# Two expert stages of one kernel: the turned weights of the first are stored and loaded again by the second

**Profile.** The page is one execution under the profiler, slowest core; times in us unless marked ns, Lnnn a source line. Parts: engine busy times, 40 slices in busy tenths (PEclk is TensorE's granted clock), DMA queues, the critical chain, the costliest instruction groups (busy, mean ns, idle before and its releaser), DMA issues. The chain is left out here.

```text
span 7918.7 us, 133994 instructions
## 1 busy us (share of the span) xinstructions
PE 7587.4 (96%) x40402; PEld 6141.2 (78%) x40403; DVE 3935.5 (50%) x8613; ACT 2454.7 (31%) x4431; POOL 1196.4 (15%) x1486
## 2 busy tenths in 40 slices
PE   5999999999999996999979999899999999999998
PEld 2888888888888875888867777688888888888886
DVE  9444544454454445676752222345444444454454
ACT  0223332333233223444442222233323333233232
POOL 0111111111111110000000000022232222222322
PEclk9999999999999998999989999899999999999999
DMA  4344443444444432111122222344343434344442
GB/s 160 111 114 117 130 127 111 117 123 124 124 126 124 121 82 76 51 48 50 48 85 99 111 111 111 139 140 157 132 151 137 155 135 146 138 158 144 139 157 81
DMA packets 281609, 932.99 MB, mean 118 GB/s; under 512 B 20545, under 2 KB 21057, under 8 KB 277184
## 3 DMA queue, kind: packets, MB, share of 16 engines
q1 hardware_dynamic: 166736, 537.17, 18.8%
q0 software_dynamic: 95904, 343.98, 15.5%
q10 hardware_dynamic: 18896, 50.86, 1.7%
HBM read 731.14 MB, written 222.82 MB: 120 GB/s over the span
## 5 line engine op out<-in xcount | busy, mean ns | idle before, releaser
L834 DVE TENSOR_TENSOR m_x_lo<-m_ps_x,m_x_hi 128x1024 fp32r<-128x1024 f32 x268 | 328.3, 1225 | 1396.2 <-ACT m_x_hi L777 1396.2
L75 PE MATMUL m_ps_u<-m_w_hi,m_x_hi 128*128 128x512 f32 x2112 | 893.2, 423 | 13.4 <-issue 13.4
L75 PE MATMUL m_ps_g<-m_w_hi,m_x_hi 128*128 128x512 f32 x2112 | 894.3, 423 | 6.1 <-DVE m_x_lo L834 6.1
L75 PE MATMUL m_ps_o<-m_w_hi,m_m_hi 128*128 128x512 f32 x2112 | 876.8, 415 | 5.7 <-issue 5.7
L77 PE MATMUL m_ps_g<-m_w_hi,m_x_lo 128*128 128x512 f32 x2112 | 836.6, 396 | 0.0
L76 PE MATMUL m_ps_g<-m_w_lo,m_x_hi 128*128 128x512 f32 x2112 | 835.9, 396 | 0.0
L76 PE MATMUL m_ps_o<-m_w_lo,m_m_hi 128*128 128x512 f32 x2112 | 835.7, 396 | 0.0
L77 PE MATMUL m_ps_o<-m_w_hi,m_m_lo 128*128 128x512 f32 x2112 | 835.0, 395 | 0.0
L77 PE MATMUL m_ps_u<-m_w_hi,m_x_lo 128*128 128x512 f32 x2112 | 834.6, 395 | 0.0
L76 PE MATMUL m_ps_u<-m_w_lo,m_x_hi 128*128 128x512 f32 x2112 | 834.4, 395 | 0.0
L847 DVE TENSOR_TENSOR m_mid<-m_silu,m_ps_u 128x512 f32<-128x512 f32 x266 | 182.8, 687 | 872.0 <-ACT m_silu L798 872.0
(11 more groups left out here) (269 smaller groups left out, 15096.5 us busy)
## 6 DMA issues: line engine op xcount, KB each, us to landing
m_gate_nat<-n_L_ffn_gate_weight_dram SPq DMA_DIRECT2D x64, 2048.0 KB, 8.1
m_up_nat<-in_L_ffn_up_weight_dram SPq DMA_DIRECT2D x64, 2048.0 KB, 7.6
m_down_nat<-n_L_ffn_down_weight_dram SPq DMA_DIRECT2D x64, 2048.0 KB, 8.9
attention_weights<-s_prob_t ACTq DMA_DIRECT2D x128, 256.0 KB, 2.1
v_prob_t<-attention_weights SPq DMA_DIRECT2D x32, 1024.0 KB, 4.8
s_xt<-after_first_moe SPq DMA_DIRECT2D x32, 512.0 KB, 3.5
v_xt<-after_first_moe SPq DMA_DIRECT2D x32, 512.0 KB, 5.8
v_res<-after_first_moe SPq DMA_DIRECT2D x32, 512.0 KB, 5.5
```

Of the source, the lines that this page charges most:

```text
L75: nc.tensor.matmul(out, x_hi, w_hi, start=start, stop=False)
L834: nc.vector.tensor_tensor(x_lo[t.par][:], ps_x[:], x_hi[t.par][:].bitcast(F32), ALU.subtract).then_inc(xlo_done, 1)
```

**Starting point.**

| what | us |
|---|---|
| median time of 3 runs | 7925.98 |
| the profiled execution, its own time | 7920.49 |
| its span in the profile | 7918.7 |
| TensorE busy (matmul) | 7587.4 (96%) |
| VectorE busy | 3935.5 (50%) |
| ScalarE busy | 2454.7 (31%) |
| GpSimd busy | 1196.4 (15%) |
| TensorE busy in 1000 to 2000 us (stage one) | 990.43 |
| TensorE busy in 6500 to 7500 us (stage two) | 986.25 |
| normalization of one tile on VectorE, in the timeline from 6001.29 to 6006.11 | 4.82 |

**Reference program.**

```python
x = x + 0.5 * _L0_ffn_ref(_layernorm(x), gate_w, up_w, down_w, topk_idx, topk_w)   # stage one
x = x + _L0_attn_ref(_layernorm(x), wq, wk, wv, wo, inv_freq)                       # attention
x = x + 0.5 * _L0_ffn_ref(_layernorm(x), gate_w, up_w, down_w, topk_idx, topk_w)   # stage two
# _L0_ffn_ref: tokens sorted by expert (4096 tokens, 4 of 32 experts each, D = 1024, I = 512), then
g = ragged_dot(xs, swapaxes(gate_weight, 1, 2), group_sizes)   # gate_weight, up_weight: E, I, D
u = ragged_dot(xs, swapaxes(up_weight, 1, 2), group_sizes)
o = ragged_dot(silu(g) * u, swapaxes(down_weight, 1, 2), group_sizes)   # down_weight: E, D, I
y = zeros.at[tok_sorted].add(o * flat_weight[:, None])
```

**Patch.**

`moe` becomes two functions. In `first_moe`, ScalarE copies every turned bank from PSUM into one of two SBUF buffers (`keep`, two banks each) ahead of the rounding, and the sync queue writes each full buffer (512 KB) to a new tensor in HBM, between the loads of the next natural weights. In `second_moe` there are no turns of weights: the sync queue loads 8 banks at a time (2 MB) already turned into `stage`, ScalarE rounds and VectorE subtracts from there. Scaling and adding of the result rows in stage two is one instruction of VectorE, with the old rows fetched earlier by GpSimd. The waits of TensorE on weight counts by expert are gone: it waits for `down_w_ready`, which VectorE raises once a tile, and for counts by tile. In stage one each down bank is turned after the three matmuls of its step, not ahead of them.

```diff
+            self.turned = dram("turned_weights", (E, P, (GU + DN) * BANK))
-            self.moe("m1", self.x.rearrange("b s h -> (b s) h"), self.sum1, self.routing)
+            self.first_moe()
             self.scores_pass()
             self.values_pass()
-            self.moe("m2", self.x2, self.sum2)
+            self.second_moe()
...
+            keep = [sb(f"keep{b}", [P, 2, BANK]) for b in range(2)]
+            KEEPS = (GU + DN) // 2
...
+                def store(e, chunks):
+                    for c in chunks:
+                        if c < GU // 2:
+                            self.hold(sp, kept_gu, e * GU + (2 * c + 2))
+                        else:
+                            self.hold(sp, kept_dn, e * DN + (2 * c + 2 - GU))
...
+                        sp.dma_start(turned[:, 2 * c * BANK:(2 * c + 2) * BANK],
+                                     keep[c % 2][:].rearrange("p b w -> p (b w)")).then_inc(kept[c % 2], 16)
                 with sp.Fori(0, E - 1) as j:
-                    load(j + 1)
+                    for q in range(3):
+                        store(j, range(q * 4, q * 4 + 4))
+                        load(j + 1, both[q:q + 1])
...
-                def gate(t, turned_gu=None, e_down=None):
+                def gate(t, e_down=None):
 
                     for k in range(DB):
-                        if e_down is not None:
-                            turn_dn(e_down, k, turned_gu)
                         three_pass(nc, ps_g[:], x_hi[t.par][:, k, :], x_lo[t.par][:, k, :],
                                    w_hi[:, k, :], w_lo[:, k, :], k == 0, k == DB - 1)
+                        if e_down is not None:
+                            turn_dn(e_down, k, t)
...
-                        pe.wait_ge(wlo_dn, turned_dn)
+                        pe.wait_ge(down_w_ready, t.n + 1)
...
-                        pe.wait_ge(wlo_gu, e_of_next * GU + DB)
-                        products(e_down, t.n + 1, lambda e: gate(t_next, e_of_next * GU + GU, e))
-                        self.hold(pe, wlo_gu, e_of_next * GU + GU)
+                        products(e_down, t.n + 1, lambda e: gate(t_next, e))
...
+                def keep_bank(e, c, b, bank, sem):
+
+                    if b % 2 == 0 and not (isinstance(e, int) and e == 0 and c < 2):
+                        self.hold(act, kept[c % 2], e * (KEEPS // 2 * 16) + (c // 2 * 16))
+                    nc.scalar.copy(keep[c % 2][:, b % 2, :], bank).then_inc(sem, 1)
+
                 def hi_gu(e, banks):
                     for b in banks:
                         act.wait_ge(wt_gu, e * GU + (b + 1))
+                        keep_bank(e, b // 2, b, bank_gu(b), kept_gu)
                         nc.scalar.copy(w_hi[:, b, :], bank_gu(b)).then_inc(whi_gu, 1)
...
+    def second_moe(self):
...
+            stage = [sb(f"stage{q}", [P, DB, BANK]) for q in range(3)]
...
+                    for q, (sem, value) in enumerate(((wlo_gu, e * GU + (DB - GU)), (wlo_gu, e * GU), (wlo_dn, e * DN))):
+                        if not first:
+                            sp.wait_ge(sem, value)
+                        sp.dma_start(stage[q][:].rearrange("p b w -> p (b w)"),
+                                     turned[:, q * DB * BANK:(q + 1) * DB * BANK]).then_inc(stage_in[q], 16)
...
+                def up(t):
+
+                    for k in range(DB):
+                        mm = three_pass(nc, ps_u[:], x_hi[t.par][:, k, :], x_lo[t.par][:, k, :],
+                                        w_hi[:, DB + k, :], w_lo[:, DB + k, :], k == 0, k == DB - 1)
+                    mm.then_inc(gu_done, 1)
...
+                def hi_gu(e, banks):
+                    for b in banks:
+                        if b % DB == 0:
+                            act.wait_ge(stage_in[b // DB], e * 16 + 16)
+                        nc.scalar.copy(w_hi[:, b, :], stage[b // DB][:, b % DB, :]).then_inc(whi_gu, 1)
...
+                    nc.vector.scalar_tensor_tensor(rows[t.par][:], ps_o[:], self.slot_w[:, bass.ds(t.n, 1)], base[:],
+                                                   ALU.mult, ALU.add).then_inc(rows_done, 1)
...
+                def lo_up_and_normalize(e, t):
+                    dve.wait_ge(xg_in[t.par], t.half * 16 + 16)
+                    for b in range(DB):
+                        lo_gu(e, [DB + b])
+                        if b:
+                            norm.part(dve, t.n, xg[t.par][:], xg[t.par][:], b - 1)
```

More of the change, by code:

```diff
@@ L470, in _, with first_moe @@
                 pe.nop().then_inc(slots_done, 1)
[L473 to L475 removed]
+    def first_moe(self):
+        nc, name = self.nc, "m1"
+        source, sums = self.x.rearrange("b s h -> (b s) h"), self.sum1
         with self.phase() as ctx:
@@ L503, in moe @@
             tok = [sb(f"tok{b}", [P, 1], I32) for b in range(2)]
[L504 to L507, removed]
+            keep = [sb(f"keep{b}", [P, 2, BANK]) for b in range(2)]
+            KEEPS = (GU + DN) // 2
+            kept_gu, kept_dn = self.sems(ctx, name, "kept_gu", "kept_dn")
+            kept = self.sems(ctx, name, "kept0", "kept1")
             target = [sb(f"target{b}", [P, 1], I32) for b in range(2)]
@@ L563, in _, with load @@
             def _(sp):
[L564 to L567, removed]
+                both = ((gate_nat, gate_d, gate_in, wt_gu, DB, GU), (up_nat, up_d, up_in, wt_gu, GU, GU),
+                        (down_nat, down_d, down_in, wt_dn, DN, DN))
+                def load(e, parts):
+                    for nat, d, sem, turned, count, per in parts:
                         sp.wait_ge(turned, e * per + (count - per))
                         sp.dma_start(nat[:], d[bass.ds(e, 1)].rearrange("o p b h -> (o p) b h")).then_inc(sem, 16)
-                if not before:
-                    load_first(sp)
-                with sp.Fori(0, E - 1) as j:
-                    load(j + 1)
+                def store(e, chunks):
[4 more added lines that the diff above has]
+                            self.hold(sp, kept_dn, e * DN + (2 * c + 2 - GU))
+                        turned = self.turned[e] if isinstance(e, int) else self.turned[bass.ds(e, 1)].rearrange(
+                            "o p w -> (o p) w")
+                        sp.dma_start(turned[:, 2 * c * BANK:(2 * c + 2) * BANK],
+                                     keep[c % 2][:].rearrange("p b w -> p (b w)")).then_inc(kept[c % 2], 16)
+                with sp.Fori(0, E - 1) as j:
+                    for q in range(3):
+                        store(j, range(q * 4, q * 4 + 4))
+                        load(j + 1, both[q:q + 1])
+                store(E - 1, range(KEEPS))
+                for q in kept:
+                    sp.wait_ge(q, E * KEEPS // 2 * 16)
             @block.gpsimd
@@ L646, in turn_gu, with turn_dn @@
                     mm.then_inc(wt_gu, 1)
-                def turn_dn(e, b, turned_gu=None):
+                def turn_dn(e, b, t=None):
                     if b == 0:
                         pe.wait_ge(down_in, e * 16 + 16)
-                    if turned_gu is not None and b < 4:
-                        pe.wait_ge(wlo_gu, turned_gu + (b - 3))
+                        if t:
+                            pe.wait_ge(norm.done, t.n + 2)
                     if b >= 4:
@@ L716, in tile @@
                         pe.wait_ge(mlo_done, t.n)
-                    products(e_next, t.n, lambda e: up(t, turned_dn, e), lambda: pe.drain().then_inc(gu_done, 1))
+                    products(e_next, t.n, lambda e: up(t, e), lambda: pe.drain().then_inc(gu_done, 1))
                     if not last:
-                        e_of_next = pe.value_load(self.expert[0:1, bass.ds(t.n + 1, 1)], min_val=0, max_val=E - 1)
                         e_down = switch_at(pe, t.n)
@@ L752, in _ @@
                 e_down = switch_at(pe, TILES - 1)
-                when(pe, e_down < E, lambda: [turn_dn(e_down, b, E * GU) for b in range(DN)])
+                when(pe, e_down < E, lambda: [turn_dn(e_down, b, At.const(TILES - 1)) for b in range(DN)])
                 def finish():
@@ L884, in _, with switch_at, when, used_count @@
                 when(dve, used > TILES - 2, lambda: tile(At.const(TILES - 1), last=True))
+    def second_moe(self):
+        nc, name = self.nc, "m2"
+        source, sums = self.x2, self.sum2
+        with self.phase() as ctx:
+            sb = lambda n, shape, dt=F32: self.sb(ctx, f"{name}_{n}", shape, dt)
+            stage = [sb(f"stage{q}", [P, DB, BANK]) for q in range(3)]
+            stage_in = self.sems(ctx, name, "stage_in0", "stage_in1", "stage_in2")
+            w_hi = sb("w_hi", [P, GU + DN, BANK], F32R)
+            w_lo = sb("w_lo", [P, GU + DN, BANK], F32R)
+            tok = [sb(f"tok{b}", [P, 1], I32) for b in range(2)]
+            base = sb("base", [P, D])
+            base_in, spot_copied = self.sems(ctx, name, "base_in", "spot_copied")
+            spot = [sb(f"spot{b}", [P, 1], I32) for b in range(2)]
+            target = [sb(f"target{b}", [P, 1], I32) for b in range(2)]
```

(252 more changed lines are left out.)

51 lines of the change are left out of this document (16 added, 35 removed).

**Effect.** The edit saved 2.4% of the run time.

The changed kernel takes 7733.07 us (median of 4 runs, 7724.86 to 7740.14) against 7925.57 us before (4 runs, 7924.92 to 7926.43). The ratio is 0.9757, with a 95% interval of 0.974 to 0.9774: 192.5 us less. The profiled spans are 7731.1 and 7918.7 us, 187.6 us apart.

The account below looks back on a forecast made before the run. The prediction took TensorE as the limit in both expert stages, busy 986 to 990 us of 1000. It summed 7926 - 378 + 62 + 90 = 7700 us and took 7680 us, with a range of 7560 to 7800 us.

Parts of the forecast that it names:

- The gain of stage two: Stage two, expert switches: TensorE loses all turns of weights, 11.8 us an expert, 32 x 11.8 = 378 us saved.
- A bubble of 2 us a switch in stage two: Stage two, expert switches: VectorE sets the pace after the up product, so TensorE waits 2 us each, 62 us.
- The gate banks that it saw running beyond the up product: Stage two, expert switches: the gate banks' 5.5 us run beyond the up product, in front of VectorE's 12 to 13 us.
- The cost in stage one: Stage one: second copy, two keep buffers and stores behind a 2 MB load cost 2 to 4 us at 31 switches, about 90 us.
- four PSUM banks hide most of the wait: Stage one, expert switches: four PSUM banks hide most of the cost of second copies and stores; no separate size given.
- The last down banks as the weak point: Stage one, expert switches: the last down banks turn over only two PSUM banks, an exception to the hiding; no separate size.
- The second copy of about 1.15 us a bank: Stage one, ScalarE: an extra 0.59 us copy makes about 1.15 us a bank, as long as TensorE's four transposes and three matmuls.
- The rival: Stage one: three loads each hold stores, ScalarE and TensorE 8.1 us, 753 us against 316 gained, 8360 us; chance of slower 0.06.
- The lean from the sum of 7700 us down to 7680 us: Whole kernel: forecast set at 7680 us, below the 7700 us sum, since TensorE may lose less to the stores.

**Why the prediction was right or wrong.**

The main cause of the outcome has two sides. Stage two no longer turns its weights, which is worth 378.7 us (2754.6 to 2375.9 us from its first to its last tile). Stage one pays 175.3 us for storing them, and 153.1 us of that comes from one thing: the 2 MB load of the next gate weights is issued just ahead of the stores of the up banks. With that load issued behind those stores, and nothing else changed, the kernel took 7577.86 us instead of 7733.07.

- **The gain of stage two, forecast 378 us: right.** It was priced from distances between tiles at a switch (21.90, 21.59 and 22.58 us against 18.09), 11.8 us an expert, and measured 378.7 us. That it fits to a microsecond is luck in part. Only 31 switches lie between the first and the last tile, so the gain was 12.2 us each, not 11.8: the tile that turns the down banks took 22.58 us in the example read, but 23.1 to 23.2 us at 23 of the 31 switches of stage two (5198.84 to 5221.91 us, for one). Distances between starts carried it; a transpose's listed length of 272 ns times 96 would have given 26 us an expert.
- **A bubble of 2 us a switch in stage two, 62 us: this step failed.** VectorE was to run late after a switch. Tiles at a switch take 18.10 us there, and TensorE is busy for all 2200 of the 2200 us from 5400 to 7600. The forecast added up eight subtractions at their listed 0.69 us and a normalization of 4.8 us, 10.3 us; woven into each other the two took 8.7. Of the 1.6 us between, 0.6 is that subtractions overlap and take 0.61 us each; the rest, by what is left over, is that they run in the pauses between the short steps of the normalization. The gate banks that it saw running beyond the up product held VectorE up by 0.6 us only (the product with the SILU starts 1.33 us after it, against 0.72 without a switch). The normalization ended 0.7 us before TensorE took its rows.
- **The cost in stage one, forecast about 90 us: the term that was mis-sized.** It measured 175.3 us, and 26.7 us more ahead of the first tile, which wasn't priced. The forecast named the ingredients, a second copy, two keep buffers and stores behind a 2 MB load, and gave them 2 to 4 us a switch; it was 5.65. It held that four PSUM banks hide most of the wait. They did hide it on that road: while ScalarE stood for 6.03 us, TensorE turned the last up banks (at 1509.55 and 1510.75 us) without waiting. But the normalization of the next rows is woven between VectorE's subtractions, so the same wait reached TensorE through the turned x: 102.2 us in all. With the idle time came some microseconds at a granted clock of 0.50, which cost about 2.9 us in the switch read closely. Over stage one the waits are 3.1 us a switch (102.2 less the 7.0 that stayed with the load issued later, over 31), and the rest of the 4.9 us that issuing the load later gave back, 1.9 us, is about what a mean granted clock of 0.98 against 1.00 makes of 2600 us and 28 switches.
- **The last down banks as the weak point, as they turn over only two PSUM banks: wrong.** TensorE waited 14.6 us in all for them, 8.0 of that once at the start.
- **The second copy of about 1.15 us a bank, level with TensorE: right that it costs little.** With the copies made and nothing stored, stage one took 14.4 us more than with neither (2757.9 against 2743.5). The size was too high: the copy and the rounding of a bank start 0.48 us apart, so a bank takes under 1 us and ScalarE catches up.
- **The rival, every load holding the stores for its full 8.1 us on the path, 8360 us: did not come.** One load of three holds them on the path, that of the gate weights, for 4.9 us a switch. The up load is issued behind the last up store, and down turns come a tile later, at 1537.86 us against 1519.62 in the switch shown.
- **The lean from the sum of 7700 us down to 7680 us** was to the wrong side. The bubble that didn't come (62 us) and the larger cost of stage one (85 us, and 27 ahead of its first tile) partly cancel. That was luck, and it is why 7733 us lies so near the sum of 7700, while the saving is 193 us and not the 246 that 7680 us stands for.

The 26.7 us ahead of the first tile of stage one come mostly with the stores: with neither copy nor stores the first tile was 1.4 us later than before, with the copies alone 7.9, with both 26.7. There the 24 banks of the first expert are turned with no products between them.

Not tried: the gate load cut into pieces, more keep buffers, and the gate load on another queue but behind the stores of the up banks. So it is open how much of the 14.8 us that stores cost with the load behind them could still go.

**What to carry to other kernels.**

A large load that isn't wanted for a long time should be issued behind the small stores that free buffers soon; here that was worth 155 us. Another queue is no way round it by itself, as the same engines carry both: on ScalarE's queue, and ahead of one more store, the load made the kernel 58 us slower (7791.44 against 7733.07). When a wait is found, follow it through every engine that shares an instruction stream with it: here it passed by the PSUM banks and came out through a normalization woven into the same loop. Price runs of short instructions by the distance between their starts, and count what the clock takes after each idle stretch of TensorE.

**What the runs showed of the hardware.**

- With a store issued on the sync engine's queue 1.4 us after a 2 MB load on ScalarE's, only the load's bytes moved from 1526 to 1529 us (0.91 MB, 99% of the engines); in the next 3 us both moved (0.64 and 0.48 MB).
- In a 3.02 us idle stretch of TensorE the granted clock fell to 0.50 (0.57 in its last microsecond), and stayed at 0.50 and then 0.67 over the 6 us from 1522 to 1528, while TensorE shows as fully busy.
- Back to back, ScalarE's copies and roundings of 128x512 start 0.48 us apart though each is listed with 0.59 us (1515.44, 1515.92, 1516.39), and VectorE's subtractions take 0.61 each in a run of eight, listed with 0.69.
